# An NNMF block as one software pipeline: layer norm, first iteration and the other 24 in one loop

### Which function is being tuned?

```python
def nnmf_conv2d(x, weight):                   # x: relu(layer norm over channels) of (8, 48, 56, 56), w: (48, 12, 3, 3)
    w = jnp.abs(weight); w = w / (w.sum(axis=(1, 2, 3), keepdims=True) + EPS)
    x = x / (x.sum(axis=1, keepdims=True) + EPS)
    h = jnp.full((N, O, H, W), 1.0 / O)
    for i in range(25):
        recon = conv_transpose2d(h, w, 1, groups=4)
        h = h * conv2d(x / (recon + EPS), w, 1, groups=4)
        h = h / (h.sum(axis=1, keepdims=True) + EPS)
    return h
...
x = x + nnmf_conv2d(relu(layernorm_cf(x)), w_nnmf)      # then an MLP, linear attention and a quantised FFN
```

### Which lines change?

`prepare` and `iterate` become one function with one pipeline of 25 x 8 updates. The layer norm of image n runs in steps n - 3 to n - 1, ahead of update n; the first iteration multiplies x by a stored `inverse` instead of computing recon. The convolution lags recon by one step, the normalisation by two. The hi and lo tiles have one buffer instead of two, written and awaited in halves. The sums of channels move from the last update bank to the second recon bank. The second half of the product into h is written in PSUM, added from there and copied to h by ScalarE; the group sum takes three adds with a PSUM operand; the norm stays in PSUM.

```diff
-UPDATES = (ITERATIONS - 1) * IMAGES
+UPDATES = ITERATIONS * IMAGES
...
-SUM_BANK = UPDATE + GROUPS - 1
+SUM_BANK = RECON + 1
...
-LAG_HI, LAG_CONV, LAG_PAIR, LAG_SUM = 1, 2, 3, 4
+LAG_CONV, LAG_SUM = 1, 2
+AHEAD_MEAN, AHEAD_STD, AHEAD_REC = -3, -2, -1
+FIRST, LAST = AHEAD_MEAN, UPDATES + LAG_SUM
+HEAD = IMAGES + 1
...
+            def update_sum(st):
...
+                pe.wait_ge(S["sum_hi_ready"], q + 1)
+                pe.wait_ge(S["sum_lo_ready"], q + 1)
+                if st.again(0) is not None:
+                    pe.wait_ge(S["ratio_ready"], 2 * st.task(0)[2] + 1)
...
+                pe.matmul(sums, ones_r[:], sum_hi[:], start=True, stop=False)
+                pe.matmul(sums, ones_r[:], sum_lo[:], start=False, stop=True).then_inc(S["csum_ready"], 1)
...
+                if (task := st.again(0)) is not None:
...
+                    for g in range(GROUPS):
+                        if g % HALF == 0:
+                            pe.wait_ge(S["h_hi_ready"], 2 * r + g // HALF + 1)
+                            pe.wait_ge(S["h_lo_ready"], 2 * r + g // HALF + 1)
+                            if st.again(1) is not None:
+                                pe.wait_ge(S["ratio_ready"], 2 * st.task(1)[2] + g // HALF + 1)
+                        if RECON + g == SUM_BANK and st.task(LAG_SUM + 1) is not None:
+                            pe.wait_ge(S["h_ready"], st.task(LAG_SUM + 1)[2] + 1)
+                        last = filtered(pe, T, TRANSPOSED, RECON + g, g, h_hi, h_lo)
...
+                    for g in range(GROUPS):
+                        if g == HALF:
+                            update_sum(st)
+                        if g % HALF == 0:
+                            pe.wait_ge(S["ratio_hi_ready"], 2 * q + g // HALF + 1)
+                            pe.wait_ge(S["ratio_lo_ready"], 2 * q + g // HALF + 1)
+                            if st.task(LAG_CONV + 1) is not None:
+                                pe.wait_ge(S["group_ready" if g == 0 else "u_copied"], st.task(LAG_CONV + 1)[2] + 1)
+                        last = filtered(pe, T, CONV, UPDATE + g, g, ratio_hi, ratio_lo)
...
...
+                if (task := st.task(LAG_CONV)) is not None:
+                    n, turn, q = task
+                    act.wait_ge(ratio_halo[n % 2], 32 * (IMAGES // 2 * turn + n // 2) + 32)
+                    for k in range(2):
+                        if st.task(LAG_CONV + 1) is not None:
+                            act.wait_ge(S["update_ready"], 2 * st.task(LAG_CONV + 1)[2] + k + 1)
+                        act.activation(inner_half(ratio_hi, k), rows_of(half(ratio[:, n % 2], k)), ACT.Copy)\
+                            .then_inc(S["ratio_hi_ready"], 1)
...
+                reciprocal(st, 0)
+                if (task := st.task(LAG_SUM)) is not None:
+                    n, _, q = task
+                    act.wait_ge(S["group_ready"], q + 1)
...
+                    act.activation(sum_hi[:], group_sum[:], ACT.Copy).then_inc(S["sum_hi_ready"], 1)
+                    act.wait_ge(S["second_u_ready"], q + 1)
+                    act.activation(half(h[0:CORE, n], 1), bank_half(UPDATE, 1), ACT.Copy).then_inc(S["u_copied"], 1)
+                reciprocal(st, 1)
...
...
+                if (n := st.first(AHEAD_MEAN)) is not None:
                     dve.wait_ge(mean_ready, n + 1)
                     dve.scalar_tensor_tensor(image_of(n), over_groups(bank(MEAN_BANK)), -1.0 / CHANNELS, image_of(n),
                                              ALU.mult, ALU.add).then_inc(centred, 1)
+                if (task := st.task(LAG_SUM)) is not None:
+                    n, _, q = task
+                    two = psum[0:CORE, UPDATE, 0:BW]
+                    dve.wait_ge(S["update_ready"], 2 * q + 2)
+                    dve.tensor_tensor(bank_half(UPDATE, 1), bank_half(UPDATE, 1), half(h[0:CORE, n], 1), ALU.mult)\
+                        .then_inc(S["second_u_ready"], 1)
...
+                    dve.tensor_tensor(two, psum[0:CORE, UPDATE + HALF, 0:BW], h[0:CORE, n, 0], ALU.add)\
+                        .then_inc(S["adds"], 1)
...
+                    dve.tensor_tensor(group_sum[:], two, h[0:CORE, n, 1], ALU.add).then_inc(S["adds"], 1)
+                    dve.wait_ge(S["adds"], 2 * q + 2)
+                    dve.tensor_tensor(group_sum[:], psum[0:CORE, UPDATE + HALF + 1, 0:BW], group_sum[:], ALU.add)\
+                        .then_inc(S["group_ready"], 1)
+                if (n := st.first(0)) is not None:
+                    dve.wait_ge(x_done, n + 1)
...
+                    dve.tensor_tensor(ratio[0:CORE, n % 2], xn[:, n], inverse[:], ALU.mult).then_inc(S["ratio_ready"], 2)
...
+                if st.again(0) is not None:
+                    inverse_times_x(st, 0)
+                    inverse_times_x(st, 1)
+                if (task := st.task(LAG_CONV)) is not None:
                     n, _, q = task
+                    dve.wait_ge(S["update_ready"], 2 * q + 1)
+                    dve.tensor_tensor(half(h[0:CORE, n], 0), bank_half(UPDATE, 0), half(h[0:CORE, n], 0), ALU.mult)\
+                        .then_inc(S["first_u_ready"], 1)
                 if (task := st.task(LAG_SUM)) is not None:
                     n, _, q = task
                     dve.wait_ge(S["sinv_ready"], q + 1)
                     dve.scalar_tensor_tensor(sums, sums, EPS_NMF, sinv[:], ALU.add, ALU.mult)\
                         .then_inc(S["snewton_ready"], 1)
                     dve.wait_ge(S["snewton_ready"], q + 1)
...
+                    dve.scalar_tensor_tensor(sums, sums, 2.0, sinv[:], ALU.subtract, ALU.mult,
                                              reverse0=True).then_inc(S["snorm_ready"], 1)
...
                     dve.wait_ge(S["snorm_ready"], q + 1)
+                    dve.wait_ge(S["u_copied"], q + 1)
+                    dve.tensor_tensor(h[0:CORE, n], over_groups(sums), h[0:CORE, n], ALU.mult).then_inc(S["h_ready"], 1)
```

More of the change, by code:

```diff
@@ new lines, with __init__, task, again @@
+AHEAD_MEAN, AHEAD_STD, AHEAD_REC = -3, -2, -1
+FIRST, LAST = AHEAD_MEAN, UPDATES + LAG_SUM
+HEAD = IMAGES + 1
+TURNS = (UPDATES - IMAGES + LAG_SUM - HEAD) // IMAGES
+CONSTANT_STEP = -1
+class Step:
+    def __init__(self, s, turns=None):
+        self.s, self.turns = s, turns
+    def task(self, lag):
+        q = self.s - lag
+        if self.turns is None:
+            return (q % IMAGES, q // IMAGES, q) if 0 <= q < UPDATES else None
+        return q % IMAGES, self.turns + q // IMAGES, self.turns * IMAGES + q
+    def again(self, lag):
+        q = self.s - lag
+        if self.turns is None:
+            return (q % IMAGES, q // IMAGES, q - IMAGES) if IMAGES <= q < UPDATES else None
+        return q % IMAGES, self.turns + q // IMAGES, self.turns * IMAGES + q - IMAGES
+    def first(self, lag):
+        q = self.s - lag
+        return q if self.turns is None and 0 <= q < IMAGES else None
@@ new lines, in pipeline, with factorise @@
+def pipeline(nc, engine, step):
+    for s in range(FIRST, HEAD):
+        step(Step(s))
+    with engine.Fori(0, TURNS) as turn:
+        for j in range(IMAGES):
+            step(Step(HEAD + j, turn))
+    for s in range(HEAD + TURNS * IMAGES, LAST):
+        step(Step(s))
+def factorise(nc, sem, T, x_dram, ln1_w, ln1_b, w_nnmf, h_dram, x_scratch, w_scratch):
+    h, xn, psum, ones_row, ones_r, bias = T["h"], T["xn"], T["psum"], T["ones_row"], T["ones_r"], T["bias"]
+    w_raw, w_sum, eye, ln_w, ln_b, band = T["w_raw"], T["w_sum"], T["eye"], T["ln_w"], T["ln_b"], T["band"]
+    rinv, inverse, ratio = T["rinv"], T["inverse"], T["ratio"]
+    h_hi, h_lo, ratio_hi, ratio_lo = T["h_hi"], T["h_lo"], T["ratio_hi"], T["ratio_lo"]
+    group_sum, sum_hi, sum_lo, sinv = T["group_sum"], T["sum_hi"], T["sum_lo"], T["sinv"]
@@ L139, in prepare @@
     square, scalars = T["square"][:], T["scalars"]
[L140 to L143 removed]
+    std0, std0_sq, rec0, rec = (scalars[:, i * BLOCKS:(i + 1) * BLOCKS, :] for i in range(4))
+    MEAN_BANK, VAR_BANK, REC_BANK, TURNED_BANK = 0, 2, 3, 7
     def image_of(n):
@@ L213, in _, with step @@
                 load(i)
-            for step in range(STEPS):
-                if (n := image(step, LAG_RATIO)) is not None:
-                    sp.wait_ge(S["ratio_ready"], n + 1)
+            def step(st):
+                if (task := st.task(0)) is not None:
+                    n, _, q = task
+                    sp.wait_ge(S["ratio_ready"], 2 * q + 2)
                     halos(sp, ratio[:, n % 2], ratio_halo[n % 2])
[L219 to L222, removed]
+                if (task := st.task(LAG_SUM)) is not None:
+                    n, _, q = task
+                    sp.wait_ge(S["h_ready"], q + 1)
+                    if st.turns is None and q >= UPDATES - IMAGES:
+                        for r in range(ROWS):
+                            sp.dma_start(out[n, r], h[r * CG:(r + 1) * CG, n]).then_inc(h_out, 16)
+                    else:
+                        halos(sp, h[:, n], h_halo[n])
+            pipeline(nc, sp, step)
```

(169 more changed lines are left out.)

432 lines of the change are left out of this document (99 added, 333 removed).

### What does the profiler show before the change?

How to read it: one execution, slowest core, us unless ns; L and a number is a source line. 1 busy time by engine, 2 the same in 40 slices (tenths; PEclk the granted TensorE clock), 3 DMA queues, 4 the chain that set the end, 5 groups by cost and what they waited for, 6 DMA issues and landing times. The chain is left out here.

```text
span 3466.8 us, 46686 instructions
## 1 busy us (share of the span) xinstructions
PE 3217.2 (93%) x16286; PEld 2638.8 (76%) x16286; DVE 2922.3 (84%) x3230; ACT 1966.2 (57%) x2430; POOL 1749.2 (50%) x810
## 2 busy tenths in 40 slices
PE   5748999999999999999999999999999994888886
PEld 3437888888888888888888888888888883544452
DVE  3956999999999999999999999999999996476663
ACT  3414555555555555555555555555555552797783
POOL 4644555555555555555555555555555553333330
PEclk8878999999999999999999999999999997999995
DMA  5000111111111111111111111111111114110200
GB/s 118 10 14 11 20 18 19 19 18 19 19 18 20 19 19 20 18 19 19 18 19 19 18 19 19 18 19 19 19 19 18 20 31 76 28 29 14 42 14 14
DMA packets 88109, 80.73 MB, mean 23 GB/s; under 512 B 43063, under 2 KB 86911, under 8 KB 86911
## 3 DMA queue, kind: packets, MB, share of 16 engines
q1 hardware_dynamic: 79806, 79.77, 14.8%
q10 hardware_dynamic: 8256, 0.38, 0.2%
HBM read 19.85 MB, written 14.49 MB: 10 GB/s over the span
## 5 line engine op out<-in xcount | busy, mean ns | idle before, releaser
L783 POOL TENSOR_TENSOR h_lo<-h,h_hi 120x1568 fp32r<-120x1568 f32 x192 | 635.3, 3309 | 1171.7 <-DVE group_sum L733 1143.0
L666 ACT ACTIVATE rinv<-banks,bias 96x784 f32<-96x784 f32 x384 | 350.7, 913 | 1113.0 <-PE banks L109 1095.4
L109 PE MATMUL banks<-ratio_hi,taps_hi 120*96 120x392 f32 x2412 | 844.4, 350 | 18.3 <-DVE ratio_lo L561 8.4
L109 PE MATMUL banks<-ratio_lo,taps_hi 120*96 120x392 f32 x2412 | 842.6, 349 | 0.0
L109 PE MATMUL banks<-ratio_hi,taps_lo 120*96 120x392 f32 x2412 | 840.4, 348 | 0.0
L109 PE MATMUL banks<-h_hi,taps_hi 120*96 120x392 f32 x2304 | 801.5, 348 | 22.9 <-POOL h_lo L783 13.1
L109 PE MATMUL banks<-h_hi,taps_lo 120*96 120x392 f32 x2304 | 800.5, 347 | 0.0
L109 PE MATMUL banks<-h_lo,taps_hi 120*96 120x392 f32 x2304 | 798.8, 347 | 0.0
L793 POOL TENSOR_TENSOR ratio_lo<-ratio,ratio_hi 120x1568 fp32r<-120x1568 f32 x192 | 633.7, 3300 | 0.6 <-ACT ratio_hi L702 0.6
L763 DVE TENSOR_TENSOR h<-h,snorm 96x1568 f32<-96x1568 f32 x192 | 568.2, 2959 | 0.1
L714 DVE SCALAR_TENSOR_TENSOR banks<-banks,rinv 96x784 f32<-96x784 f32 x384 | 374.4, 975 | 182.2 <-ACT rinv L669 182.2
(11 more groups left out here) (202 smaller groups left out, 3629.9 us busy)
## 6 DMA issues: line engine op xcount, KB each, us to landing
ratio<-ratio SPq DMA_DIRECT2D x400, 63.0 KB
h<-h SPq DMA_DIRECT2D x384, 63.0 KB
xn<-x_scratch SPq DMA_DIRECT2D x32, 147.0 KB
h_scratch<-h SPq DMA_DIRECT2D x64, 73.5 KB
x_in<-in_x SPq DMA_DIRECT2D x8, 588.0 KB, 9.5
h_in<-h_scratch SPq DMA_DIRECT2D x8, 588.0 KB, 13.1
out<-result SPq DMA_DIRECT2D x8, 588.0 KB, 6.4
x_scratch<-in_x SPq DMA_DIRECT2D x8, 294.0 KB, 6.2
```

The source lines that it names most:

```text
L109: last = pe.matmul(out, T[taps][:, kind, t, :], v[:, g * BLOCKS:(g + 1) * BLOCKS, at:at + SIDE], start=(n == 0), stop=(n == 3 * TAPS - 1))
L666: act.activation(half(rinv, k), bank_half(RECON, k), ACT.Ln, bias=bias[:, 1:2])\
L783: pool.tensor_tensor(h_lo[:, n % 2, :, 1:1 + SIDE], rows_of(h[:, n]), h_hi[:, n % 2, :, 1:1 + SIDE].bitcast(F32), ALU.subtract).then_inc(S ...
```

### What were the times without the change?

| what | value |
|---|---|
| profiled execution, its span | 3468.55 us, 3466.8 us |
| PE, DVE, ACT, POOL busy | 3217.2, 2922.3, 1966.2, 1749.2 us |
| window 1000 to 2000 us: PE, DVE, ACT, POOL busy | 999.8, 934.0, 573.0, 552.3 us, granted clock 1.00 |
| window 200 to 270 us: PE, DVE busy | 37.2, 30.3 us, granted clock 0.69 |
| h <- h x snorm (96x1568, L763): mean of 192; the two last | 2.96 us; 2.25, 1.79 us |
| last instruction on h ends | 2906.5 us |

### What was predicted before the run?

TensorE was taken to set the loop's pace, with the new chain through bank 1 lengthening its step. The sum 3469 + 85 (loop) - 77 (head) - 7 (drain) = 3470, plus 5 for small waits, gave 3475 us, range 3435 to 3512.

### Did it help?

New time over old: 0.9928, so faster.

The kernel takes 3444.14 us (median of 4 executions, 3440.03 to 3445.74) against 3469.03 before: ratio 0.9928, 95% interval 0.991 to 0.9945, faster by 25 us (0.7%). The profiled execution is the fastest of the four (3440.03 us, span 3438.3).

A forecast was written before the change was run, and what follows sets the result against it.

The forecast's parts named there:

- TensorE leaves no room: In the long loop 74 matmuls fill a step of 13.6 us, so taking work off VectorE gains nothing there.
- The loop through bank 1: Recon group 1 waits for the product into h: about 14.07 us a step against 13.63, about 85 us more.
- The seven VectorE terms: In that chain: product, Newton step 1.01 each; ratio, first update half about 0.89 each; two short 0.59 each; product into h 1.78.
- the front: In that chain, from recon group 1's start until its second half is ready for VectorE: 7.26 us.
- The head: Ahead of the loop: updates start about 70.88 us, first recon's second half comes near 187 to 200, 70 to 83 saved.
- PSUM operands: The product that normalises h gets a PSUM operand: 1.78 us instead of 2.96, work taken off VectorE.
- The drain: The drain of 33 us has two lags instead of four: about 7 us less.
- The margin: Small waits in so tight a loop would rather add: say 5 us.
- The other side: Faster, chance 0.36: bank 1 loop closes earlier, TensorE keeps 13.63 us a step, head and drain pure gain: about 3387 us.

### Why was the prediction wrong?

The prediction said 3475 us (3435 to 3512), slower the likeliest, from two large terms that nearly cancel: a loop made 85 us longer and a head made 77 us shorter. The kernel took 3444.14 us, 25 us less than before and not more. Both mechanisms were there; the direction came out wrong because one term was mis-sized. Of the 31 us between forecast and measurement the loop is 31.4; the rest nearly cancels (5 us of margin and 3.3 of the head one way, 3.1 of the drain, 2.1 in the layers behind and 3.6 between the profiled executions and the medians the other).

- **Main cause of the outcome.** The head, up to the second half of the first recon that follows the first iteration, got 80.3 us shorter (270.50 to 190.23 us), and the loop of 191 steps, from there to the last recon, 53.6 us longer, because TensorE waits for the product into h at a bank that the channel sums now share with recon. The largest part of the head's gain that a run sets apart is that the first iteration runs straight into the second: with three empty steps put between them, and the second made to wait until all images are normalised, the kernel took 3470.04 us, 25.9 more and the same as before the change (ratio 1.0008).
- **TensorE leaves no room: right within 10 us.** It was said that 74 matmuls fill a step of 13.6 us, so that relieving VectorE brings nothing in the loop. VectorE lost 146 us of busy time and its long product went from 2.96 to 1.79 us, but once the new wait was gone the step was 13.57 us, with TensorE busy for 1000 of 1000 us, against 13.63 before. The loop of those kernels is 10.1 and 11.4 us shorter than before the change, which the prediction put at nothing; from 350 to 2800 us the kernel before had 8.6 us of weight loads waiting for VectorE's norm.
- **The loop through bank 1: right in kind, mis-sized. This is the step that failed.** The channel sums were put into the PSUM bank that recon group 1 writes. It was said that recon group 1 therefore waits for the last VectorE product of the step before, and that this chain closes in 14.07 us against 13.63, 85 us in all. It closes in 13.92 us in one step shown and 13.91 in the mean, (2846.38 - 190.23)/191: 53.6 us in all. The seven VectorE terms held (6.79 us from the second half's first product to the end, as against 6.76). What was too long was the front, from the load of group 1's weights to that first product: 7.26 us forecast, 7.08 measured. About 0.07 us of the difference comes from a row in which VectorE was still busy with the group sum, not waiting for the reciprocal: before, the product began 1.91 us after ScalarE's logarithm (1508.60 to 1510.51), after the change 1.84 (1509.56 to 1511.40). About 0.10 us is the start: in the flow a matmul begins 0.18 us after the load of its weights (1501.59 to 1501.77 before) and so does the next load, behind the wait the matmul begins with its load (both at 1518.24 after) and the next load 0.08 us later. A sum that stands against a bound has to be right to the difference of the two: 0.16 us of 14 made 31 us in 191 steps, over a third of the expected loss.
- **What shows that it is this chain.** With the norm written to SBUF, so that bank 1 is free 1.79 us earlier, the kernel took 3391.71 us; with VectorE's norm placed ahead of the first half of the update, which takes one product of 0.89 us out of the chain, 3386.38 us. Both have a step of 13.57 us, with the same single buffers and the same lag. In the loop the chain costs 63.7 to 64.9 us by the traces (2656.2 us against 2592.5 and 2591.2). By the medians the two kernels are only 52 to 58 us faster, as their heads are 15.8 and 11.1 us longer; they are 78 to 83 us faster than before the change.
- **The head: right in its total, partly by luck.** 70 to 83 us were forecast, 80.3 measured: the second half of the first recon was forecast for 187 to 200 us and came at 190.23. Two errors inside offset each other: the updates start at 64.9 us and not at 70.9, and the four steps with convolution and norm take 73.2 us (74.35 to 147.56) and not about 64. Its parts, read from the two traces: 16.5 us before the first ratio, 23.2 between the ratios of the eight images, 40.6 behind the last. Of the last, draining and filling is 28.5 by the run with empty steps; the 12 left stand beside the shorter lags and the missing boundary between two blocks, which weren't tried apart. The other two parts are read from the traces alone. In the middle one VectorE has less to do: the ratio took 3.43 to 5.11 us for seven images of eight and takes 1.78 with the stored inverse. The granted clock was also higher from 100 to 200 us (0.93 against 0.84); its share isn't known.
- **PSUM operands.** The prediction counted them as relief for VectorE alone, and gave them no share in the head. With the head's two long products (x times 1/std, h times its norm) reading both operands from SBUF, the changed kernel took 3453.72 us, 9.6 more: with one operand in PSUM they took 1.79 us, also beside a GpSimd instruction (157.39 us, with GpSimd at work from 154.19 to 161.13); with both in SBUF they took 1.79 to 5.44 us. That is not their share in the gain over the kernel before, where only two of these 16 products stretched. In the loop of the changed kernel the place of the operand costs nothing either way: the product runs while GpSimd is idle (in the step shown GpSimd ends at 1515.63, the product starts at 1516.40, and the next GpSimd work starts at 1518.94), and with the norm in SBUF its mean was 1.79 us. The Trainium skill, "SBUF — State Buffer", section "Who interferes with whom", says that a VectorE instruction with two SBUF inputs contends with a GpSimd instruction that reads SBUF, and one with at most one such input, outside the 2-port perf modes, doesn't. The traces of the head agree: 1.94 and 5.44 us with two, 1.79 with one.
- **The drain: half as large.** 7 us were forecast, 3.9 measured (33.4 to 29.5).
- **The margin.** 5 us were added for small waits that might come up in so tight a loop. The profile names none: from 1000 to 2000 us TensorE waited only for the product into h (32.8 us before weight loads, 1.5 before matmuls).
- **The other side.** The price named for a chain that closes in time was 3387 us (its own terms, 3469 - 77 - 7, give 3385). The two kernels in which the chain closes in time take about that, 3391.71 and 3386.38, but by other parts: the head is shorter by 64.4 and 69.2 us and not by 77, and the loop is 10.1 and 11.4 us shorter and not equal. So it was a bound that a small edit reaches, not an outcome of this change.

### What carries over to other kernels?

When a tile moves to a buffer that an earlier stage writes, add up the whole loop from that write to the last reader, and compare it with the step that the busiest engine sets: here 13.91 against 13.57 us cost 64 us in 191 steps, where the merged pipeline had won 80 ahead of them. Take each link of such a sum from a row in which the engine was really waiting for its input, since the margin is the difference of two nearly equal numbers. And where two loops follow each other over the same data, look at the drain and fill between them: here it was worth 26 us of 3444.

### What did the runs show that I had not expected?

- Behind the wait for the product into h, TensorE starts its first matmul together with its weight load (both at 1518.24 us), where in the flow the matmul comes 0.18 us later. An idle time of 0.45 us costs the step only 13.91 - 13.57 = 0.34 us.
- GpSimd's instructions stretch as well when VectorE reads two SBUF operands beside them: its pair of `ratio_lo` took 5.79 us in the head when the long products read SBUF alone, against 4.27 in the changed kernel, and 3.42 to 3.45 us in the loop.
- The head's length differs between kernels that do the same in it. The kernel with the empty steps has the same work as the changed one up to the last ratio and reached it 3.2 us later (176.07 against 172.85). From the first to the last ratio the changed kernel took 108.0 us and the one with the norm placed first 115.7, at granted clocks of 0.90 and 0.80 from 100 to 150 us; whether the order or the clock did that isn't shown. Differences of about 3 us in the head are not read as effects of an edit here, and the 9.6 us of the SBUF operands are uncertain by as much.
